# Attention loop and projection loads reordered: adapters earlier, values in pairs of groups, exponentials ahead of an eviction

## The edit

In the projection, x of tile 1 is loaded before Wo, and pass i waits for xn of tile i + 1 and loads tile i + 2 ahead of its stores, where it waited for xn of tile i and loaded tile i + 1. The loop of SyncE is unrolled. The adapters' arrays down and upr get their own place and are loaded after the first tile's stores; their transposes in the first pass of the core phase are spread two to a step over steps 0 to 7, where they were four to a step over steps 4 to 7.

In the core phase TensorE does all output units of a step before probsT; values handles two groups in steps 0, 2, 4 and 6 and pT has four buffers for two; step 5 has two output units for three and step 6 two for one; the first half of update waits for qlo alone. VectorE does low_k of the next sample before the reciprocal of step 6. ScalarE does the four exponentials of a step before evict_pT of the same step.

```diff
...
                     sp.dma_start(t[:, :, :], d[name]).then_inc(d_c, 16)
+                sp.wait_ge(s_xn, 1)
+                load(1)
...
                     if more:
-                        sp.wait_ge(s_xn, i + 1)
-                        load(i + 1)
+                        sp.wait_ge(s_xn, i + 2)
+                        load(i + 2)
                     for m in range(3):
...
                 body(0, True)
-                with sp.Fori(1, NT - 1) as i:
-                    body(i, True)
-                body(NT - 1, False)
+                load_adapters(sp)
+                for i in range(1, NT):
+                    body(i, i + 2 < NT)
                 for m in range(3):
...
-        mx = sb("mx", [P, 2, 4]); pr = sb("pr", [P, 2, 4, T]); pT = sb("pT", [P, 2, 4, T]); rsum = sb("rsum", [P, 2, 4])
+        mx = sb("mx", [P, 2, 4]); pr = sb("pr", [P, 2, 4, T]); pT = sb("pT", [P, 4, 4, T]); rsum = sb("rsum", [P, 2, 4])
...
         s_zero = sem("s_zero"); s_str = sem("s_str"); s_sev = sem("s_sev")
...
         UNITS = [(half, 4 * part + kk) for part in range(2) for half in range(2) for kk in range(4)]
-        AT = [0, 3, 5, 7, 8, 10, 13, 14, 16]
+        AT = [0, 3, 5, 7, 8, 10, 12, 14, 16]
         STEPS = C + 2
...
                 sp.dma_start(iota8[:, :], d["iota_b"][:, 0:E]).then_inc(d_c, 16)
+                sp.dma_start(route[:, :], d["L0_ffn_route_w"]).then_inc(d_a, 16)
                 load_qk(0, 1)
                 load_v(0, 0)
-                sp.dma_start(down[:, :], d["L0_ffn_A"].rearrange("e r n -> (e r) n")).then_inc(d_a, 16)
-                sp.dma_start(route[:, :], d["L0_ffn_route_w"]).then_inc(d_a, 16)
-                for kc in range(KC):
-                    sp.dma_start(upr[:, kc, :, :], d["L0_ffn_Bw"][:, kc * P:(kc + 1) * P, :].rearrange("e o r -> o e r")).then_inc(d_a, 16)
                 sp.wait_ge(s_tk, 1)
...
                     if z.core:
-                        wait(sp, s_pv, i, NG, 0)
+                        wait(sp, s_pv, i, 4, 0)
                         load_v(i, 1)
...
                     if z.ahead:
-                        sp.wait_ge(s_pv, NG * i + 4)
+                        sp.wait_ge(s_pv, 4 * i + 2)
                         load_v(i + 1, 0)
...
                             maxima(i, s)
+                        if s == 6 and z.ahead:
+                            low_k(i + 1, 0, 0)
                         if z.has(s, 1):
...
                             low_q(i + 1, 0, 1)
-                        if s == 6 and z.ahead:
-                            low_k(i + 1, 0, 0)
                         if s == 6 and z.wo:
...
-                    if s == 4:
+                    if s == 0:
                         pe.wait_ge(d_a, 16 * (2 + KC))
-                    for n in range(4 * s - 16, 4 * s - 12):
+                    for n in range(2 * s, 2 * s + 2):
                         kc, bank = n % KC, B_O + n % 2
...
                 def values(i, s):
-                    n, g = i * NG + s - 3, (s - 3) % NG
-                    if g % 4 == 0:
-                        pe.wait_ge(d_v[g // 4], 16 * i + (0 if s < 3 else 16))
-                        wait(pe, s_olo, i, 2, g // 4)
-                    pe.wait_ge(s_pte, n + 1)
-                    cols = slice((g % 4) * T, (g % 4 + 1) * T)
-                    for jj in range(4):
-                        rows = slice(32 * jj, 32 * jj + 32)
-                        last = M(ps[rows, B_PV, cols], vk[:, g // 4, rows], pT[:, (s - 3) % 2, jj, :], start=True, stop=True)
+                    half = (s // 4 + 1) % 2
+                    if s % 4 == 0:
+                        pe.wait_ge(d_v[half], 16 * i + (16 if s else 0))
+                        wait(pe, s_olo, i, 2, 0 if s else -1)
+                    pe.wait_ge(s_pte, NG * i + s - 2)
+                    for n in range(s - 4, s - 2):
+                        cols = slice((n % 4) * T, (n % 4 + 1) * T)
+                        for jj in range(4):
+                            rows = slice(32 * jj, 32 * jj + 32)
+                            last = M(ps[rows, B_PV, cols], vk[:, half, rows], pT[:, n % 4, jj, :], start=True, stop=True)
                     last.then_inc(s_pv, 1)
...
                     pe.wait_ge(s_whe, i - 1)
-                    if ahead:
-                        pe.wait_ge(s_ql, 2 * i + 3)
-                        pe.wait_ge(s_kl, 2 * i + 3)
                     for half in range(2):
+                        if ahead:
+                            pe.wait_ge((s_ql, s_kl)[half], 2 * i + 3)
                         M(ps[:, B_X + 1 - half, :], whT[:, :], up[:, half * 512:half * 512 + 512], start=True, stop=True).then_inc(s_up, 1)
...
                             scores(i, s)
-                        output(i, units[:1])
+                        output(i, units)
                         if z.has(s, 2):
                             probsT(i, s)
-                        output(i, units[1:2])
-                        late = (s - 3) % 4 == 0
-                        if z.has(s, 3) and not late:
+                        if s % 2 == 0 and z.has(s, 4):
                             values(i, s)
-                        output(i, units[2:])
-                        if z.has(s, 3) and late:
-                            values(i, s)
-                        if z.first and s >= 4:
+                        if z.first:
                             adapters(s)
...
                 def evict_adapters(s):
-                    for n in range(4 * s - 16, 4 * s - 12):
+                    for n in range(2 * s, 2 * s + 2):
                         kc, bank = n % KC, B_O + n % 2
...
-                    act.wait_ge(s_pv, NG * i + 4 * half + 4)
+                    act.wait_ge(s_pv, 4 * i + 2 * half + 2)
                     if half:
...
                     act.wait_ge(s_pt, n + 1)
-                    wait(act, s_pv, i, NG, s - 3)
-                    A(pT[:, s % 2, :, :].rearrange("p j t -> p (j t)"), ps[:, B_PT, :], ACT.Copy).then_inc(s_pte, 1)
+                    wait(act, s_pv, i, 4, s // 2 - 2)
+                    A(pT[:, (s - 2) % 4, :, :].rearrange("p j t -> p (j t)"), ps[:, B_PT, :], ACT.Copy).then_inc(s_pte, 1)
...
                     for s in range(NG):
-                        if z.first and s > 4:
+                        if z.first and s > 0:
                             evict_adapters(s - 1)
...
                             high_output(i, 0)
+                        if z.core:
+                            exps(i, s)
                         if z.has(s, 2):
                             evict_pT(i, s)
-                        if z.core:
-                            exps(i, s)
...
         d_w = ctx.enter_context(nc.semaphore("d_w"))
         d_wo = [ctx.enter_context(nc.semaphore(f"d_wo{j}")) for j in range(2)]
...
             adapt = keep("adapt", [P, KC, E + E * R]); up = keep("up", [P, L])
+            down = keep("down", [P, L]); upr = keep("upr", [P, KC, E, R])
...
+            def load_adapters(sp):
+
+                sp.dma_start(down[:, :], d["L0_ffn_A"].rearrange("e r n -> (e r) n")).then_inc(d_a, 16)
+                for k in range(KC):
+                    sp.dma_start(upr[:, k, :, :], d["L0_ffn_Bw"][:, k * P:(k + 1) * P, :].rearrange("e o r -> o e r")).then_inc(d_a, 16)
+
         vals, idxs = sb("vals", [P, C, 8]), sb("idxs", [P, C, 8])
...
         d_weff = ctx.enter_context(nc.semaphore("d_weff"))
```

More of the change, by code:

```diff
@@ L510, in late_enough, with project_phase @@
     return not isinstance(i, int) or i * per + extra > 0
-def project_phase(nc, d, cst, s4d_out, qkv_out, x, xn, xhi, xlo, wraw, d_w, wlo, wohi, woraw, wolo, load_wo, d_wo):
+def project_phase(nc, d, cst, s4d_out, qkv_out, x, xn, xhi, xlo, wraw, d_w, wlo, wohi, woraw, wolo, load_wo, d_wo, load_adapters):
     ctx = ExitStack()
@@ L768, in _, with core_phase @@
                     evict_x(i + 1)
-def core_phase(nc, d, cst, s4d_out, qkv_out, HO, adapt, up, wohi, wolo):
+def core_phase(nc, d, cst, s4d_out, qkv_out, HO, adapt, up, down, upr, d_a, wohi, wolo):
     ctx = ExitStack()
@@ L782, in core_phase @@
         mask = sb("mask", [P, T]); iota8 = sb("iota8", [P, E])
-        down = sb("down", [P, L]); route = sb("route", [E, L]); upr = sb("upr", [P, KC, E, R])
+        route = sb("route", [E, L])
         q = sb("q1", [P, 2, 512]); k = sb("k1", [P, 2, P]); vk = sb("vk", [P, 2, P])
@@ L795, in core_phase @@
         NA = 2 * KC
-        d_c = sem("d_c2"); d_a = sem("d_a"); d_h = sem("d_h2"); d_qk = [sem("d_qk0"), sem("d_qk1")]; d_v = [sem("d_v0"), sem("d_v1")]
+        d_c = sem("d_c2"); d_h = sem("d_h2"); d_qk = [sem("d_qk0"), sem("d_qk1")]; d_v = [sem("d_v0"), sem("d_v1")]
         s_zero = sem("s_zero"); s_str = sem("s_str"); s_sev = sem("s_sev")
@@ L1915, in build @@
         d_w = ctx.enter_context(nc.semaphore("d_w"))
+        d_a = ctx.enter_context(nc.semaphore("d_a"))
         d_wo = [ctx.enter_context(nc.semaphore(f"d_wo{j}")) for j in range(2)]
@@ L1949, in load_wo @@
```

(8 more changed lines are left out.)

## What the kernel has to compute

```python
h = h + attn(layernorm(h), Wq, Wk, Wv, Wo)          # per token: 32 heads of 32, 8 key/value heads
#   q, k, v = rope(n @ Wq), rope(n @ Wk), n @ Wv
#   out = softmax(causal(q @ k.T / sqrt(32))) @ v @ Wo
h = h + ffn(layernorm(h), route_w, A, Bw)
#   logits = n @ route_w.T ; one expert of 8 per token, weighted by its logit
#   out = (weight * (n @ A.T)) @ Bw.T               # rank 16 for each expert
```

## Baseline

| what | before |
|---|---|
| median of the timed runs | 1487.67 us |
| profiled execution, its own time | 1490.87 us |
| its span in the trace | 1489.0 us |
| TensorE busy | 1244.1 us (84%) |
| VectorE, ScalarE, GpSimd busy | 886.9, 552.2, 491.8 us |
| mean granted TensorE clock | 0.919 |
| stretch 700 to 800 us (core phase): TensorE, VectorE, ScalarE, GpSimd busy | 90.95, 67.03, 64.00, 27.17 us |
| stretch 330 to 380 us (projection): TensorE, VectorE busy | 47.49, 20.92 us |

### Its profile

How to read it: one execution, slowest core, us unless ns; L and a number is a source line. 1 busy time by engine, 2 the same in 40 slices (tenths; PEclk the granted TensorE clock), 3 DMA queues, 4 the chain that set the end, 5 groups by cost and what they waited for, 6 DMA issues and landing times. The chain is left out here.

```text
span 1489.0 us, 21038 instructions
## 1 busy us (share of the span) xinstructions
PE 1244.1 (84%) x6459; PEld 909.7 (61%) x6459; DVE 886.9 (60%) x1793; ACT 552.2 (37%) x1756; POOL 491.8 (33%) x524
## 2 busy tenths in 40 slices
PE   1278748999999868998999999998848999399998
PEld 1136546777777646666666666666623445288887
DVE  7979963444433345666666666666566664645452
ACT  3376530111000056666666666666312222210000
POOL 5516732222222222222222222222157652422221
PEclk8668769999999969999999999999958889699999
DMA  4138882112211131111111111110040000011111
GB/s 95 42 101 238 260 197 66 71 70 70 70 70 70 64 81 37 52 45 35 35 35 44 37 35 35 52 44 19 15 155 1 0 1 1 14 43 42 42 42 57
DMA packets 87424, 92.57 MB, mean 62 GB/s; under 512 B 27466, under 2 KB 63436, under 8 KB 87252
## 3 DMA queue, kind: packets, MB, share of 16 engines
q1 hardware_dynamic: 87380, 92.04, 20.3%
HBM read 58.47 MB, written 33.55 MB: 62 GB/s over the span
## 5 line engine op out<-in xcount | busy, mean ns | idle before, releaser
L893 POOL TENSOR_TENSOR pr<-pr,rsum 128x512 f32<-128x512 f32 x128 | 133.1, 1040 | 372.6 <-DVE rsum L926 372.6
L919 DVE TENSOR_TENSOR ps<-ps,mask 128x512 f32<-128x512 f32 x128 | 89.6, 700 | 173.8 <-PE ps L1064 173.2
L1233 ACT ACTIVATE pr<-ps,mx 128x128 f32<-128x128 f32 x512 | 181.0, 376 | 16.3 <-DVE mx L921 16.3
L714 PE MATMUL ps<-whi,xhi 128*128 128x512 f32 x384 | 152.3, 397 | 1.4 <-DVE xlo L638 1.4
L716 PE MATMUL ps<-whi,xlo 128*128 128x512 f32 x384 | 150.5, 392 | 0.0
L715 PE MATMUL ps<-wlo,xhi 128*128 128x512 f32 x384 | 150.5, 392 | 0.0
L1227 ACT ACTIVATE pT<-ps 128x512 f32<-128x512 f32 x128 | 77.0, 602 | 145.0 <-PE ps L1071 145.0
L745 ACT ACTIVATE xhi<-ps 128x512 fp32r<-128x512 f32 x32 | 19.2, 599 | 264.2 <-PE ps L716 256.8
L1096 PE MATMUL ps<-wohi,ohi 128*128 128x512 f32 x256 | 112.6, 440 | 0.0
L1233 ACT ACTIVATION_READ_ACCUMULATOR pr<-ps,mx 128x1 f32 x512 | 111.4, 218 | 0.0
L603 POOL TENSOR_TENSOR qkv<-qkv,rp 128x512 f32<-128x512 f32 (+1 forms) x48 | 60.2, 1254 | 130.5 <-DVE rp L659 130.5
(11 more groups left out here) (277 smaller groups left out, 2752.0 us busy)
## 6 DMA issues: line engine op xcount, KB each, us to landing
qkv_out<-qkv SPq DMA_DIRECT2D x48, 256.0 KB, 2.0
s4d_out<-X SPq DMA_DIRECT2D x16, 512.0 KB, 3.5
x<-s4d_out SPq DMA_DIRECT2D x16, 512.0 KB, 3.6
q<-qkv_out SPq DMA_DIRECT2D x32, 256.0 KB, 2.5
h<-s4d_out SPq DMA_DIRECT2D x16, 512.0 KB, 4.0
out<-work SPq DMA_DIRECT2D x16, 512.0 KB, 2.6
basis<-in_basis SPq DMA_DIRECT2D x8, 512.0 KB, 3.3
wb<-in_L_ffn_W_base SPq DMA_DIRECT2D x16, 256.0 KB
```

The source lines that it names most:

```text
L714: M(out, xhi[:, k, :], whi[:, k, n], start=(k == 0), stop=False)
L893: G.tensor_tensor(tile, tile, rsum[:, (s - 1) % 2, :].unsqueeze(2).to_broadcast([P, 4, T]), ALU.mult).then_inc(s_pn, 1)
L919: V.tensor_tensor(tile, tile, mask[:, :].unsqueeze(1).to_broadcast([P, 4, T]), ALU.subtract).then_inc(s_msk, 1)
L1233: last = A(pr[:, g % 2, j, :], ps[:, B_S + g % 2, j * T:(j + 1) * T], ACT.Exp, bias=mx[:, g % 2, j:j + 1], scale=-1.0, accum_out=rsum[:, g ...
```

## Timing with the edit

The kernel now needs 4.3% less time.

Four runs with the change took 1413.43 to 1426.63 us, median 1423.11 us; the kernel before took 1485.95 us (median of four). The ratio is 0.957, 95% interval 0.951 to 0.963: faster by 63 us.

A forecast was written before the change was run, and what follows sets the result against it. TensorE was taken to bound both changed stages, so only its idle time could be won. Projection 20, core loop 23 and core start 4 us sum to 47: 1487.7 - 47 = 1441 us, range 1424 to 1460 us.

The forecast's parts named there:

- The steady core loop: Core phase: 1.5 us a pass won, of some 2.7 us of TensorE's waits ahead of values and update, over 15 passes: 23 us.
- step 3: Core loop pass: gains only about 0.3 us of its 1.08, as a later xT holds routes back to about 806.2 us.
- The wait of update for klo: Core loop: of the 1.28 us that update waits for klo a half is left, since khi too comes later on ScalarE.
- The waits at the end of a pass: Core loop: values in pairs, a step later, no longer wait for pT or olo; some 0.6 us of the 1.5.
- Exponentials ahead of the eviction: ScalarE, core loop: with step 2's exponentials ahead of evict_pT, its 0.64 us pushes xT back to about 806.2 us.
- The strongest way to the other side: Core phase: eight late pT evictions a pass each delay the next transposes 0.64 us, adding 82 us: about 1523 us; slower 0.04.
- The projection: Projection: with x loaded a tile earlier, nearly all of the transposes' 22.5 us wait for xn comes back: 20 us.
- The start of the core loop: Start of the core phase: spread transposes and earlier loads give about 4 us, most of it the 3.0 us wait for adapt.

## Afterwards

### Why the prediction fell short of the gain

The direction, the bound and the places of the gain were right; the time came out at 1423.1 us against 1441 us forecast with 1424 as the low end. The main cause of the gain is idle time of TensorE that was removed. In the traces the projection fell from 315.9 to 290.9 us and the core phase from 577.6 to 533.3 us, at a granted clock of 1.00 in the steady parts of both, with the same matmuls. The forecast had 20, 23 and 4 us for the projection, the steady core loop and its start; the traces have 25.0, 33.8 (with 1.0 us more at the end) and 9.6 us. Each term was too small.

**The steady core loop, forecast 1.5 us a pass, measured 2.70 us (33.47 to 30.77 us).** This is the step that failed most. The forecast was made of 0.3 us in step 3, half of the 1.28 us that update waited for klo, and, what is left to 1.5 us, some 0.6 us for the other waits of values. Work moves between neighbouring steps, so they are compared by twos:

| steps | forecast gain, us | before, us | after, us | difference |
|---|---|---|---|---|
| 1 and 2 | none | 6.99 | 7.00 | 0.01 |
| 3 and 4 | 0.3 | 8.86 | 8.58 | -0.28 |
| 5 and 6 | 0.64 | 9.09 | 7.83 | -1.26 |
| 7 and 0 | 0.6 | 8.53 | 7.36 | -1.17 |

- Step 3 came out as forecast: little comes back there, because routes then waits for xT, 0.74 us a pass.
- The wait of update for klo, forecast to stay by half. Steps 5 and 6 gave 1.26 us, about the whole of it. The forecast's reason was right and its conclusion wrong: klo is ready 3.56 us after the first matmul of step 6 before and 4.46 us with the change, since khi is late on ScalarE. But the moved output unit fills about 0.7 us, and the first half of update, which needs no klo, runs while klo is made; the second half still waits a little, so that update lasts 2.24 us for 1.95 us. Before, and then with the change:

```profile
784.88 1.16 DVE L937 SCALAR_TENSOR_TENSOR klo<-ps,khi 32x128 fp32r<-32x128 f32 x4
786.18 1.95 PE L1132 MATMUL ps<-up,whT 128*128 128x512 f32 x4 [1.27 <-DVE klo L937]
```

```profile
768.29 1.19 DVE L936 SCALAR_TENSOR_TENSOR klo<-ps,khi 32x128 fp32r<-32x128 f32 x4 [0.86 <-ACT khi L1190]
768.42 2.24 PE L1131 MATMUL ps<-up,whT 128*128 128x512 f32 x4
```

  Undoing this part alone (one output unit for two ahead of update in step 6, klo begun later, both halves of update behind it) lengthened the pass by 1.60 us. That is more than the 1.26 us, as the eviction of pT is then late as well.
- The waits at the end of a pass, forecast at 0.6 us, gave 1.17 us in steps 7 and 0. The rows before show 0.40 us ahead of values in step 7 and 0.29 us ahead of the scores behind it, so some 0.5 us of the gain stood in no wait row. Doing values in every step again, nothing else, made these two steps 1.15 us and the pass 1.4 us longer. How the part outside the rows divides between short waits that a row hides and the fewer groups of matmuls stays open. Splitting the output units around the transposes again cost 0.53 us a pass, but 0.48 us of it in step 0 is the transposes' new wait for pT, and three of the split steps lost nothing.

In all, TensorE's wait rows fell from 3.0 to 0.9 us a pass, 2.1 of the 2.70 us. Undone one by one, the three parts are worth 1.60 + 1.4 + 0.53 = 3.5 us. The new order on ScalarE costs some, and the parts overlap.

**Exponentials ahead of the eviction, forecast as a loss through a later xT: right in sign, and the size by luck.** With the eviction put first again, and all else as in the change, a pass took 30.19 us for 30.77 us and the kernel 1404.2 us. So this part of the change costs 0.58 us a pass, 8.2 us over the core phase. The forecast had 0.64 us of delay for xT. Through xT only 0.14 us is lost (step 3, 4.87 us against 4.73 us). Most of it acts in step 2 (4.47 us against 4.12 us), where the next transposes wait for the eviction.

**The strongest way to the other side, eight waits of 0.64 us a pass for pT and 1523 us: didn't happen.** TensorE waits for pT 5.9 us in all. The next transposes stand behind the output units of their step, which give ScalarE the time. Where the units were split around the transposes, the wait was 0.32 us in step 0 and 0.42 us in step 2, and it rose from 0.1 to 0.8 us a pass where the unit was moved out of step 6.

**The projection, forecast 20 us, measured 25.0 us.** The mechanism was right: the transposes' wait for xn fell from 22.5 to 1.8 us, by 20.7 us. With the loads of x in their old place and all else as changed, the stage took 317.8 us. The forecast of the row was met; the other 4.3 us stood in no wait row. The step that failed is reading the gain from the row. A tile before and one with the change:

```profile
361.08 0.39 PE L716 MATMUL ps<-whi,xlo 128*128 128x512 f32 x1
362.57 1.09 PE L703 MATMUL ps<-ident,xn 128*128 128x128 f32 x8 [1.10 <-DVE xn L633]
```

```profile
348.66 0.40 PE L718 MATMUL ps<-whi,xlo 128*128 128x512 f32 x1
348.90 1.04 PE L705 MATMUL ps<-ident,xn 128*128 128x128 f32 x8
```

The transposes started 1.49 us after the matmul ahead and now start after 0.24 us: 1.25 us, where the row has 1.10 us. At 0.15 us a tile this gives some 2 us of the 4.3 us (an estimate); the rest wasn't placed. Part of the wait came from SyncE's loop: with the load in its old place, unrolling brought the time between the last store and the next load from 0.52 to 0.05 us and a tile from 18.73 to 18.27 us, 0.46 of the 1.51 us a tile. Whether the unrolling adds anything once the load is early was not tested. The first two tiles gained 5.4 us (from 41.5 to 36.1 us), where x no longer stands behind Wo.

**The start of the core loop, forecast 4 us, measured 9.6 us.** It was sized by the idle times ahead of the adapters' transposes. Putting the adapters' loads and transposes back made the first two passes 64.4 us for 52.5 us, and these idle times grew by only 4.2 us of the 11.9 us. The term left out the clock: in the first stretch the granted clock was 0.62 with them put back and 0.86 with the change, and over the two passes it was 0.78 and 0.97, and 0.85 before the change. So more of the work is done at 1.2 GHz; how many us this is was not measured apart. The Trainium skill, "TensorE: Matmul & The Clock Gate", section "What's actually happening", says that the throttled state is the default and that activity releases it; the two clocks of the first stretch, with 3.0 and 4.0 matmuls a us, agree with that. The order of the core loop has a share too: with values in every step the first two passes took 57.0 us, and with the output units split 55.0 us.

**What stays open.** The changed stages gained 69.4 us in the trace and the medians differ by 62.8 us. The profiled execution with the change was 10 us faster than its median, and the one before, at 1490.87 us, 5 us slower than its own. Of the four runs with the change only the clock is known: 1413.43, 1419.64, 1426.57 and 1426.63 us came with mean granted clocks of 0.934, 0.922, 0.920 and 0.915. The correlation stage, whose code is the same in all, took from 183.2 to 191.7 us in the eight traced kernels, at mean granted clocks of 0.85 and 0.81; it can hold most of this difference, and that it did in the untraced runs is argued, not shown.

### What to carry to other kernels

Where one in-order engine sets the pace, put its long independent work ahead of the instruction that needs another engine's result, and let the part that needs no such result go first: one more output unit ahead of update, with its first half free of klo, took away a wait of 1.27 us though klo itself came 0.9 us later. Measure such a change by the length of a steady pass in the trace, and step by step, rather than by the whole time or by the sum of the wait rows. Those rows fell by 2.1 us a pass where the pass fell by 2.70 us, and with the units split they rose by 0.7 us where it rose by 0.53 us. A row begins at the modelled end of the matmul ahead, so start to start shows more: 0.32 us were lost in step 2 where the row had 0.15 us. On a helping engine, do first what the bounding engine will need first: the short eviction of 0.6 us ahead of the four exponentials would have been worth 0.58 us a pass here.

### What the runs showed of the hardware

- SyncE's loop was not free where a load stood right behind its branch: 0.52 us from store to load in the loop, 0.05 us unrolled, and 0.46 us a tile on TensorE, with the load on the path in both. The loop alone was not put back.
- A matmul of 512 columns is followed by the next after 0.23 us, and after 0.32 us where it comes behind a group of four transposes (788.05 to 788.37 us in the kernel with the units split).
- The granted clock of a stage differs between kernels that are the same there. Correlation and shift before and then with the change (columns: stretch, length, busy time and count of PE, PEld, DVE, ACT, POOL, then granted clock, DMA share, GB/s):

```profile
1102.00:1295.00 193.00, 151.65 (x459) 76.63 (x460) 120.40 (x304) 51.11 (x87) 107.19 (x175) 0.81 0.05 20
```

```profile
1033.00:1217.00 184.00, 142.41 (x458) 73.92 (x458) 121.07 (x304) 51.22 (x87) 108.31 (x175) 0.85 0.05 21
```

The same matmuls, 9 us apart, at 0.81 and 0.85 of full clock. With the eviction first the stage took 183.5 us and with the adapters' loads and transposes put back 191.7 us, though both have the same order of the projection and neither touches that stage. The medians of the change and of the kernel with the eviction first differ by 19 us where their traces show 8.2 us; their ranges are 13.2 and 2.0 us wide, and the mean granted clocks of their runs lie between 0.915 and 0.934 and between 0.925 and 0.929. With the loads of x put back the four runs took 1439.74, 1440.42, 1446.98 and 1455.49 us at 0.926, 0.930, 0.920 and 0.913. This is a hint that the rest is of this kind, and no more than that.
